# The causal triangle of the scores: a second matmul into PSUM in place of GpSimd's affine_select

## The chip, the cores and the metric

The kernel runs on one core of a Trainium2 chip. The metric is device time in microseconds (us), the median of several runs. The engines of the core are named as in the profile: PE (TensorE, matmuls; PEld is its weight load), DVE (VectorE), ACT (ScalarE), POOL (GpSimd) and SP (SyncE, here only DMA issue). Each engine runs its own instructions in the order written; semaphores tie them together.

## The reference, cut to what matters

Images are cut into patches and projected to tokens, joined with text tokens, passed through one attention layer of linear cost, and then through a block in which each of 4 heads has 4 "experts" (different queries, same keys and values) with causal softmax attention. The change touches the last of these:

```python
q = jnp.einsum('bnsd,neod->bneso', sx, wq)      # 16 batches, 4 heads, 4 experts, s=708, d=16
k = jnp.einsum('bnsd,nod->bnso', sx, wk)
v = jnp.einsum('bnsd,nod->bnso', sx, wv)
causal = jnp.where(jnp.tril(jnp.ones((s, s), bool)), 0.0, -jnp.inf).astype(x.dtype)
scores = jnp.einsum('bnesd,bntd->bnest', q, k) * d ** 0.5 + causal
att = jax.nn.softmax(scores, axis=-1)
qkv = jnp.einsum('bnest,bntd->bnesd', att, v)
```

A query sees the keys at its own place and before it. The rest of the block (gates over the experts, two layer norms, a small feed-forward, another gate) is computed per batch in many small instructions.

## The kernel before, in words

The 708 tokens make 6 tiles of 128 (the last has 68 rows). A first part handles tokens and the linear attention for pairs of batches. The main part then runs one iteration per batch. An iteration has 88 slots, 22 for each of the 4 heads, and every engine walks through the same slots in the same written order. In one iteration three batches are in work: batch `it` has its scores, exponentials and weighted sums (C), batch `it + 1` its row maxima (M), batch `it + 2` its projections (A), and batch `it - 1` its gates, norms and feed-forward (D1).

What a slot holds, as far as the change touches it:

- PE, `scores` (L1159 of the profile): one matmul of a key tile (128 keys as rows of the result) with the queries of one or more experts, into one of two PSUM banks in turn. The 22 units of a head are listed in `UNITS_S`: key tile j, first query, width, first expert, number of experts. Only queries from the key tile's own place on are computed. Of a unit that begins at `lo == j * P`, the first 128 queries (68 for the last tile) of each expert form the diagonal block; there, half of the scores belongs to keys that lie after the query.
- PE, `max_scores` (L1174): scores the other way round (queries as rows), for the row maxima of the next batch, into one of three other banks. On its diagonal blocks a second matmul (L1177) already adds a triangle of 0 and -1e30: `MASKB` as weights, the identity `IDB` broadcast over the experts as moving operand.
- ACT, `exponentials` (L630): waits for the semaphore `scores` and writes exp of the bank to the SBUF tile `PT[j]`.
- DVE, `maximum` (L811): the row maxima of the bank that `max_scores` filled. DVE also does most of the D1 and A work: norms (L855, L861, L864, L867), masks of zeros (L963), gates (L926 to L952), sums for the next batch (L893 to L905), the splitting of the maxima (L820 to L833).
- POOL, `mask` (L507): one slot after the last unit of key tile j, an `affine_select` sets the entries of `PT[j]`'s diagonal block that lie above the triangle to 0. Six of them in a head. POOL's other work in the slots: splits of the projections (L536, L538), gates (L547, L555), powers for the norms (L566), the output (L572, L577).
- PE, `weighted_sums` (L1197): from slots 12, 18, 24 and 27 of a head on, values times `PT[j]`, four experts in four column strips. It waits for the semaphore `masked` of its tile:

```python
if first_of_tile:
    pe.wait_ge(S("masked"), (b * HEADS + n) * TILES + j + 1)
```

A head has 14 units with a diagonal block: 8 with one expert (128 columns of diagonal), 4 with two experts (256), one with four (512), and one of the last tile with four (4 x 68 = 272).

Of the kernel before, what the change touches and what calls it, by code (L numbers as in the profile page):

```python
# [19 lines left out]
P = 128  # L20
# [6 lines left out]
TILES = -(-SEQ // P)  # L27
TAIL = SEQ - (TILES - 1) * P
PADDED = TILES * P
HEADS, EXPERTS, D = 4, 4, 16  # L30
# [92 lines left out]
UNITS_S = []  # L123
# [15 lines left out]
UNITS = len(UNITS_S)  # L139
assert UNITS == len(UNITS_M) == 22  # L140
SLOTS = HEADS * UNITS
# [11 lines left out]
LAST_UNIT = [max(u for u, x in enumerate(UNITS_S) if x[0] == j) for j in range(TILES)]  # L153
# [3 lines left out]
KDIM = PARTS * D  # L157
MROWS = 3

MASK_LAG, OT_AT, SEL_AT = 1, 27, 35  # L160

# [22 lines left out]
def rows(tile):  # L186
    return P if tile < TILES - 1 else TAIL


def build(nc, a, out):  # L190
    ctx = ExitStack()
    with ctx:
        signals = {}

        def S(name):

            if name not in signals:
                signals[name] = ctx.enter_context(nc.semaphore(name))
            return signals[name]

        def sb(name, shape, dt=F32, stack=ctx):
            return stack.enter_context(nc.sbuf_tensor(name, shape, dt))
# [4 lines left out]
        IDB = sb("IDB", [P, P], BF16)  # L207
        MASKB = sb("MASKB", [P, P], BF16)
# [15 lines left out]
        PS = ctx.enter_context(nc.psum_tensor("PS", [P, 8, BANK], F32))  # L224
# [37 lines left out]
        PT = [sb(f"PT{j}", [P, EXPERTS, SEQ - j * P]) for j in range(TILES)]  # L262
# [16 lines left out]
        QA = [sb(f"QA{p}", [P, HEADS * EXPERTS, SEQ], BF16) for p in range(2)]  # L279
        KA = [sb(f"KA{p}", [P, HEADS, SEQ], BF16) for p in range(2)]  # L280
# [52 lines left out]
        def apart(eng):  # L333


            eng.sem_inc(S("apart"), 1)
# [6 lines left out]
        def at_least(eng, name, value):  # L343

            if isinstance(value, int) and value <= 0:
                return
            if name in STEPS:
                done(eng, name, value)
            else:
                eng.wait_ge(S(name), value)  # L350

        def halves(width):

            return ((0, width // 2), (width // 2, width))

        S_BANKS, M_BANKS, PV_BANK, MISC = (0, 1), (2, 3, 4), 5, 7

        def ring_bank(banks, p, slot):


            return banks[(slot + (p if SLOTS % len(banks) else 0)) % len(banks)]

        def bank_left(banks, it, p, slot):

            ring = len(banks)
            if slot >= ring:
                return it * SLOTS + slot - ring + 1
            last = max(x for x in range(SLOTS) if ring_bank(banks, 1 - p, x) == ring_bank(banks, p, slot))
            return (it - 1) * SLOTS + last + 1
# [117 lines left out]
        def _(pool):  # L487
# [10 lines left out]
                    pool.wait_ge(S("cleared"), n + 1)  # L498

            def iteration(it, p, C, M, A, D1, prev_a, first, slots=range(SLOTS)):  # L500
                def mask(b, n, j):

                    r = rows(j)
                    units = [u for u, x in enumerate(UNITS_S) if x[0] == j and x[1] == j * P]
                    pool.wait_ge(S("exped"), b * SLOTS + n * UNITS + max(units) + 1)
                    apart(pool)
                    pool.affine_select(out=PT[j][0:r, :, 0:r], in_=PT[j][0:r, :, 0:r], pattern=[[0, EXPERTS], [1, r]],  # L507
                                       compare_op=ALU.is_ge, fill=0.0, base=0, channel_multiplier=-1
                                       ).then_inc(S("masked"), 1)

                for slot in slots:
                    if A:
                        b = it + 2
# [12 lines left out]
                        for idx, at in enumerate(PROJ_AT):  # L526
                            if slot == at + OUT_LAG + 3:
                                half, c = PROJ_HALF[idx // 2], idx % 2
                                lo, hi = halves(SEQ)[c]
# [11 lines left out]
                    if D1:  # L541
                        b = it - 1
# [24 lines left out]
                        if slot == SLOTS - 1:  # L567

                            done(pool, "fgate", b + 1)
                            if not first_out(it):  # L570
# [5 lines left out]
                            pool.wait_ge(S("out_gated"), b + 1)  # L576
                            pool.tensor_tensor(OUT[:, :, :], OUT[:, :, :], H[:, bass.ds(b, 1), :, :].rearrange("p o t e -> p (o t) e"),  # L577
                                               ALU.add).then_inc(S("out_made"), 1)
                    for n in range(-1, HEADS):
                        for j in range(TILES):  # L580
                            if slot == n * UNITS + LAST_UNIT[j] + MASK_LAG:
                                if n >= 0 and C:
                                    mask(it, n, j)
                                if n < 0 and D1:
                                    mask(it - 1, HEADS - 1, j)

            zeros = [(WKBD[:, :], 0.0), (WQBD[:, :], 0.0), (VOBD[:, :], 0.0), (GTB[:, :], 0.0), (KVW[:, :], 0.0),
                     (WV[:, :, :], 0.0), (WQ[E:P, :, :], 0.0), (WK[E:P, :], 0.0), (NEG_HALF, -0.5), (K2N[:, :, P:P + 1], 1.0),
# [25 lines left out]

            pool.wait_ge(S("h2_done"), PAIRS)
            schedule(pool, iteration)

        @block.scalar
# [515 lines left out]
        def _(pe):  # L1134
            last_taken = [None, 0]

            def iteration(it, p, C, M, A, D1, prev_a, first, slots=range(SLOTS)):
# [9 lines left out]
                def side(width):  # L1147
                    return PS[:, MISC, 0:width]

                def scores(slot):  # L1150

                    n, u = divmod(slot, UNITS)
                    j, lo, w, e0, ne = UNITS_S[u]
                    r = rows(j)
                    if slot % (SLOTS // 2) == 0:
                        pe.wait_ge(S(f"max_in{n // 2}"), 16 * (it + 1))
                    at_least(pe, "exped", bank_left(S_BANKS, it, p, slot))
                    h0 = n * EXPERTS + e0
                    pe.matmul(PS[0:r, ring_bank(S_BANKS, p, slot), 0:ne * w], KA[p][:, n, j * P:j * P + r],  # L1159
                              QA[p][:, h0:h0 + ne, lo:lo + w], start=True, stop=True).then_inc(S("scores"), 1)  # L1160

                def max_scores(b, q, slot):

# [18 lines left out]
                def weighted_sums(b, n, q, piece):  # L1182

                    _, j, lo, hi = PIECES[piece]
                    r = rows(j)
                    first_of_tile = piece == 0 or PIECES[piece - 1][1] != j
                    last_of_tile = piece == len(PIECES) - 1 or PIECES[piece + 1][1] != j
                    if first_of_tile:
                        pe.wait_ge(S("masked"), (b * HEADS + n) * TILES + j + 1)
                    if piece == 0:  # L1190
                        at_least(pe, "ot", b * HEADS + n)
                        if n == 0:
                            pe.wait_ge(S("va"), 2 * b + 2)
                    bank, at = divmod(lo, BANK)
                    of_bank = [x for x, (_, _, lo_x, _) in enumerate(PIECES) if lo_x // BANK == bank]
                    for e in range(EXPERTS):
                        mm = pe.matmul(PS[32 * e:32 * e + 32, PV_BANK + bank, at:at + hi - lo], VA[q][0:r, j, n, :],  # L1197
                                       PT[j][0:r, e, lo - j * P:hi - j * P], start=(piece == of_bank[0]),
                                       stop=(piece == of_bank[-1]))
                    if last_of_tile:  # L1200
                        mm.then_inc(S("summed"), 1)
# [28 lines left out]
                for slot in slots:  # L1230
                    if C:
                        if slot == 0:
                            pe.wait_ge(S("cleared"), CLEARS)
                        scores(slot)
# [4 lines left out]
                    for n in range(-1, HEADS):  # L1239
                        for piece, (at, *_) in enumerate(PIECES):  # L1240
                            if slot == n * UNITS + at:
                                if n >= 0 and C:
                                    weighted_sums(it, n, p, piece)
                                if n < 0 and D1:
                                    weighted_sums(it - 1, HEADS - 1, 1 - p, piece)
# [10 lines left out]
                    if A:  # L1256
                        b = it + 2
# [6 lines left out]
                        if slot == RESID_AT and known_first_heads(b):  # L1264
                            side_bank("resid", b + 1)
                            pe.wait_ge(S("xft"), 2 * b + 2)
                            for t in range(TILES):
                                mm = pe.matmul(side(TILES * D)[:, t * D:(t + 1) * D], XFT[p][0:E + 1, t * P:(t + 1) * P],
                                               HLT[:, b * D:(b + 1) * D], start=True, stop=True)
                            mm.then_inc(S("resid_psum"), 1)  # L1270
                        for idx, at in enumerate(PROJ_AT):
                            if slot == at:
                                half, c = PROJ_HALF[idx // 2], idx % 2
                                lo, hi = halves(SEQ)[c]
# [4 lines left out]
                                w = WQ[:, half, :] if half < 2 else WK[:, :]  # L1279
                                pe.matmul(side(hi - lo), w, XFT[p][:, lo:hi], start=True, stop=True).then_inc(S("proj"), 1)  # L1280
                    if M:
                        for c, at in enumerate(V_AT):
                            if slot == at:
                                b = it + 1
                                t0, t1 = ((0, TILES // 2), (TILES // 2, TILES))[c]
                                side_bank("va", 2 * b + c + 1)
                                for t in range(t0, t1):
                                    mm = pe.matmul(side(BANK)[:, (t - t0) * P:(t - t0 + 1) * P], XFT[1 - p][:, t * P:(t + 1) * P],
                                                   WV[:, :, :], start=True, stop=True)
                                mm.then_inc(S("v_psum"), 1)  # L1290
                    if D1:
                        b = it - 1
# [6 lines left out]
                        for c, at in enumerate(FC1_AT):  # L1299
                            if slot == at:  # L1300
                                lo, hi = halves(PADDED)[c]
# [3 lines left out]
                        if slot == FC2_AT:  # L1305
                            side_bank("fc2", b + 1)
                            pe.wait_ge(S("hxt"), 2 * b + 2)
                            for t in range(TILES):
                                mm = pe.matmul(side(TILES * E)[:, t * E:(t + 1) * E], HXT[:, t * P:(t + 1) * P], F2,  # L1309
                                               start=True, stop=True)  # L1310
# [7 lines left out]
                        if slot == FG_AT:  # L1318
                            side_bank("fg_logits", b + 1)
                            pe.wait_ge(S("fot"), 2 * b + 2)  # L1320
                            for t in range(TILES):
                                mm = pe.matmul(side(TILES * HEADS)[:, t * HEADS:(t + 1) * HEADS], FXT[:, t * P:(t + 1) * P], FGW,
                                               start=True, stop=True)
# [141 lines left out]
```

## Time and profile before

| | |
|---|---|
| median of 3 runs | 1642.63 us (1641.8 to 1645.17) |
| profiled execution | 1642.18 us, of which the span from first to last instruction is 1640.1 us |
| granted TensorE clock, mean over the span | 0.967 of full speed |
| busy: PE, DVE, ACT, POOL | 1422.0, 1301.0, 935.6, 717.5 us |
| matmuls | 12474 |

The busy time of PE counts matmuls with modelled ends, which overlap the next one, so 87% is not PE at its peak. What PE really takes for one matmul in a stream is read from the start of one to the start of the next.

### The profile page before, as it was taken

What the parts mean: (1) busy time and instruction counts of PE and PEld (TensorE: products, weight loads), DVE (VectorE), ACT (ScalarE), POOL (GpSimd) and SP (SyncE); (2) the same over time, 40 slices, a digit from 0 to 9 for tenths busy, and PEclk for the clock granted to TensorE, in tenths of its full rate; (3) what the DMA queues carried; (4) which work ended last, traced back from release to release, by engine and by line L of the source; (5) the groups of instructions that cost most, each with busy time, mean ns of one, the idle gap of its engine ahead of it and who ended that gap; (6) DMA issues with size and microseconds to landing.
All of it is one profiled execution on the core that took longest, in us unless ns stands there. A gap on an engine that the chain in (4) does not pass through costs nothing.

```text
span 1640.1 us, 33025 instructions
## 1 busy us (share of the span) xinstructions
PE 1422.0 (87%) x12474; PEld 817.1 (50%) x12474; DVE 1301.0 (79%) x2624; ACT 935.6 (57%) x2039; POOL 717.5 (44%) x838
## 2 busy tenths in 40 slices
PE   4996789989898989898999989898989898989852
PEld 3884345545454545454554545454545454544331
DVE  7673787888888898979898888888888989787332
ACT  1543146656565666666565666565656666665730
POOL 6343213344445454535445454444444545442432
PEclk7998799999999999999999999999999999999985
DMA  5202352223232222223232323232322222230000
GB/s 208 89 31 31 46 69 36 40 35 44 35 44 34 34 32 33 30 34 44 35 44 36 44 35 44 35 44 35 44 35 35 30 35 31 33 40 3 6 5 5
DMA packets 59638, 65.83 MB, mean 40 GB/s; under 512 B 20312, under 2 KB 58200, under 8 KB 58456
## 3 DMA queue, kind: packets, MB, share of 16 engines
q1 hardware_dynamic: 59048, 62.59, 25.9%
q8 instruction: 99, 1.62, 0.4%
q10 hardware_dynamic: 432, 1.13, 0.2%
q14 instruction: 59, 0.48, 0.1%
HBM read 13.31 MB, written 2.90 MB: 10 GB/s over the span
## 4 chain that ended last, share of the span: by engine, by line
PE 50%; DVE 31%; ACT 7%; issue 6%; POOL 5%; SPq 0%; POOLq 0%; ACTq 0%; DVEq 0%
PE PS L1197 12%; DVE NM L811 11%; PE PS L1159 9%; PE PS L1174 8%; PE PS L1209 4%; POOL S L566 4%; ACT PT L630 4%; PE PS L1227 2%; DVE NP L811 2%; DVE OT L840 2%; PE PS L1304 2%; PE PS L1177 2%; DVE Y L955 2%; PE PS L1309 1%; DVE YC L861 1%
## 5 line engine op out<-in xcount | busy, mean ns | idle before, releaser
L630 ACT ACTIVATE PT<-PS 128x392 f32<-128x392 f32 (+3 forms) x1408 | 689.9, 522 | 283.5 <-PE PS L1159 278.7
L811 DVE TENSOR_REDUCE NM<-PS 128x1 f32<-128x452 f32 (+4 forms) x1216 | 690.3, 587 | 164.7 <-PE PS L1174 105.6
L1174 PE MATMUL PS<-KA,QA 125*128 125x452 bf16 (+5 forms) x2048 | 490.7, 292 | 58.8 <-DVE NM L811 28.1
L1159 PE MATMUL PS<-QA,KA 128*128 128x392 bf16 (+3 forms) x1408 | 484.3, 346 | 64.4 <-ACT PT L630 57.6
L507 POOL TENSOR_SCALAR_AFFINE_SELECT PT<-PT 128x512 f32<-128x512 f32 (+1 forms) x384 | 248.3, 656 | 374.6 <-ACT PT L630 373.1
L1197 PE MATMUL PS<-PT,VA 128*32 128x196 f32 (+4 forms) x5120 | 305.9, 366 | 0.4 <-POOL PT L507 0.4
L1174 PEld LDWEIGHTS PS<-KA,QA 125*128 125x128 bf16 (+1 forms) x2048 | 181.5, 100 | 203.6 <-DVE NM L811 93.4
L1159 PEld LDWEIGHTS PS<-QA,KA 128*128 128x128 bf16 (+1 forms) x1408 | 143.8, 103 | 250.8 <-ACT PT L630 162.8
L1177 PE MATMUL PS<-MASKB,IDB 128*128 128x128 bf16 (+3 forms) x896 | 226.7, 253 | 0.0
L1197 PEld LDWEIGHTS PS<-PT,VA 128*32 128x32 f32 x5120 | 137.6, 109 | 151.5 <-issue 124.5
L566 POOL TENSOR_TENSOR S<-S,NEG_HALF 128x24 f32<-128x24 f32 x32 | 137.0, 4281 | 2.7
L811 DVE TENSOR_REDUCE NP<-PS 128x2 f32<-128x392 f32 (+1 forms) x192 | 113.6, 600 | 28.3 <-PE PS L1177 28.1
L1209 PEld LDWEIGHTS PS<-W3S,OT 128*128 128x128 f32 x768 | 102.5, 191 | 27.9 <-ACT NT L644 11.8
L1209 PE MATMUL PS<-W3S,OT 128*128 128x84 f32 x768 | 104.8, 273 | 8.1 <-ACT NT L644 4.7
L1177 PEld LDWEIGHTS PS<-MASKB,IDB 128*128 128x128 bf16 (+1 forms) x896 | 89.5, 100 | 31.0 <-issue 0.2
L679 ACT COPY QR<-PS 128x354 f32<-128x354 f32 x96 | 43.5, 453 | 61.9 <-PE PS L1280 61.9
L840 DVE TENSOR_TENSOR OT<-PS,MT 128x708 f32<-128x708 f32 x64 | 56.9, 889 | 14.8 <-PE PS L1197 12.3
L563 POOL TENSOR_SCALAR S<-S 128x24 f32<-128x24 f32 x32 | 6.7, 211 | 136.6 <-DVE S L858 136.6
L538 POOL TENSOR_TENSOR Q<-QR,Q 128x354 bf16<-128x354 f32 x64 | 63.3, 990 | 5.3
L536 POOL TENSOR_SCALAR Q<-QR 128x354 bf16<-128x354 f32 x64 | 39.5, 617 | 52.8 <-DVE QR L914 50.4
L555 POOL TENSOR_TENSOR MIXP<-RAW,S 128x384 f32<-128x384 f32 x64 | 52.5, 893 | 7.7 <-DVE S L952 6.6
L1280 PE MATMUL PS<-XFT,WQ 128*128 128x354 f32 x128 | 50.6, 477 | 1.1 <-ACT QR L679 1.1
(198 smaller groups left out, 1603.5 us busy)
## 6 DMA issues: line engine op xcount, KB each, us to landing
QA<-Q SPq DMA_DIRECT2D x192, 177.0 KB, 6.4
X<-in_x SPq DMA_DIRECT2D x8, 1176.0 KB, 7.1
KA<-K SPq DMA_DIRECT2D x128, 44.2 KB, 6.8
KA<-K2B SPq DMA_DIRECT2D x64, 44.2 KB, 7.0
MT<-MK SPq DMA_DIRECT2D x64, 44.2 KB, 4.4
out<-OUT SPq DMA_DIRECT2D x16, 160.0 KB
H<-in_txt SPq DMA_DIRECT2D x8, 256.0 KB, 7.4
QA<-NT SPq DMA_DIRECT2D x32, 33.2 KB
```

Source lines behind the costliest of these rows:

```text
L507: pool.affine_select(out=PT[j][0:r, :, 0:r], in_=PT[j][0:r, :, 0:r], pattern=[[0, EXPERTS], [1, r]], compare_op=ALU.is_ge, fill=0.0, base= ...
L538: pool.tensor_tensor(low, src, mid, ALU.subtract).then_inc(S("q3"), 1)
L555: pool.tensor_tensor(MIXP[:, k6, :, :].rearrange("p k d e -> p k e d"), RAW[:, n, :, 0:RAWC].rearrange("p t (e c) -> p t e c", e=EXPERTS)[ ...
L566: pool.tensor_tensor(S1[:, v + 1, :], S1[:, v, :], NEG_HALF, ALU.pow).then_inc(S(f"{name}_rstd"), 1)
L630: act.activation(PT[j][0:r, e0:e0 + ne, lo - j * P:lo - j * P + w], PS[0:r, ring_bank(S_BANKS, p, slot), 0:ne * w].rearrange("p (e w) -> p ...
L811: dve.tensor_reduce(dst, PS[0:r, ring_bank(M_BANKS, 1 - p, slot), 0:ne * w].rearrange("p (e w) -> p e w", e=ne), AX.X, ALU.max, negate=Tru ...
L840: stage(dve.tensor_tensor(OT[:, 0:SEQ], PS[:, PV_BANK:PV_BANK + 2, :].rearrange("p a w -> p (a w)")[:, 0:SEQ], MT[q][:, n, :], ALU.mult), ...
L1159: pe.matmul(PS[0:r, ring_bank(S_BANKS, p, slot), 0:ne * w], KA[p][:, n, j * P:j * P + r], QA[p][:, h0:h0 + ne, lo:lo + w], start=True, sto ...
L1174: mm = pe.matmul(bank[:, e * w:(e + 1) * w], QA[q][0:P - MROWS, n * EXPERTS + e0 + e, s0:s0 + r], KA[q][0:P - MROWS, n, lo:lo + w], start= ...
L1177: mm = pe.matmul(bank.rearrange("p (e w) -> p e w", e=ne)[:, :, w - r:w], IDB[:, 0:r], MASKB[:, 0:r].rearrange("p (e w) -> p e w", e=1).br ...
L1197: mm = pe.matmul(PS[32 * e:32 * e + 32, PV_BANK + bank, at:at + hi - lo], VA[q][0:r, j, n, :], PT[j][0:r, e, lo - j * P:hi - j * P], start ...
L1209: mm = pe.matmul(side(TILES * SELC)[:, t * SELC:(t + 1) * SELC], OT[:, t * P:(t + 1) * P], SEL[:, n, :], start=True, stop=True)
```

## The change

A diagonal unit of `scores` no longer ends its accumulation with the first matmul. A second one adds `MASKB` transposed (0 or -1e30) to the first 128 (or 68) columns of each expert in the same bank, and the semaphore `scores` is raised by that one. The exponentials of the masked entries are then 0. `affine_select` and the semaphore `masked` are gone, and `weighted_sums` waits for the last exponential of its tile instead. `MASKB` and `IDB` are in SBUF already.

```diff
-MASK_LAG, OT_AT, SEL_AT = 1, 27, 35
+OT_AT, SEL_AT = 27, 35
...
             def iteration(it, p, C, M, A, D1, prev_a, first, slots=range(SLOTS)):
-                def mask(b, n, j):
-
-                    r = rows(j)
-                    units = [u for u, x in enumerate(UNITS_S) if x[0] == j and x[1] == j * P]
-                    pool.wait_ge(S("exped"), b * SLOTS + n * UNITS + max(units) + 1)
-                    apart(pool)
-                    pool.affine_select(out=PT[j][0:r, :, 0:r], in_=PT[j][0:r, :, 0:r], pattern=[[0, EXPERTS], [1, r]],
-                                       compare_op=ALU.is_ge, fill=0.0, base=0, channel_multiplier=-1
-                                       ).then_inc(S("masked"), 1)
-
...
-                    for n in range(-1, HEADS):
-                        for j in range(TILES):
-                            if slot == n * UNITS + LAST_UNIT[j] + MASK_LAG:
-                                if n >= 0 and C:
-                                    mask(it, n, j)
-                                if n < 0 and D1:
-                                    mask(it - 1, HEADS - 1, j)
...
-                    pe.matmul(PS[0:r, ring_bank(S_BANKS, p, slot), 0:ne * w], KA[p][:, n, j * P:j * P + r],
-                              QA[p][:, h0:h0 + ne, lo:lo + w], start=True, stop=True).then_inc(S("scores"), 1)
+                    bank = PS[0:r, ring_bank(S_BANKS, p, slot), 0:ne * w]
+                    diagonal = lo == j * P
+                    mm = pe.matmul(bank, KA[p][:, n, j * P:j * P + r], QA[p][:, h0:h0 + ne, lo:lo + w], start=True, stop=not diagonal)
+                    if diagonal:
+                        mm = pe.matmul(bank.rearrange("p (e w) -> p e w", e=ne)[:, :, 0:r], MASKB[0:r, 0:r],
+                                       IDB[0:r, 0:r].rearrange("p (e w) -> p e w", e=1).broadcast_to((r, ne, r)),
+                                       start=False, stop=True)
+                    mm.then_inc(S("scores"), 1)
...
-                        pe.wait_ge(S("masked"), (b * HEADS + n) * TILES + j + 1)
+                        pe.wait_ge(S("exped"), b * SLOTS + n * UNITS + LAST_UNIT[j] + 1)
```

## Rows read from the trace of the kernel before

**Rows 1.** The page: PE's busy time, then the chain by engine and line.
```profile
PE 1422.0 (87%) x12474; PEld 817.1 (50%) x12474; DVE 1301.0 (79%) x2624; ACT 935.6 (57%) x2039; POOL 717.5 (44%) x838
...
PE 50%; DVE 31%; ACT 7%; issue 6%; POOL 5%; SPq 0%; POOLq 0%; ACTq 0%; DVEq 0%
PE PS L1197 12%; DVE NM L811 11%; PE PS L1159 9%; PE PS L1174 8%; PE PS L1209 4%; POOL S L566 4%; ACT PT L630 4%; PE PS L1227 2%; DVE NP L811 2%; DVE OT L840 2%; PE PS L1304 2%; PE PS L1177 2%; DVE Y L955 2%; PE PS L1309 1%; DVE YC L861 1%
```

**Rows 2.** Waits, whole span: who <- for whom, us in total, times, longest.
```profile
POOL PT L507 <- ACT PT L630: 373.1, 158, 6.7
ACT PT L630 <- PE PS L1159: 278.7, 335, 5.5
```

**Rows 3.** Waits of PE's matmuls alone, whole span.
```profile
PE PS L1197 <- POOL PT L507: 0.4, 1, 0.4
```

**Rows 4.** Instruction groups by shape, PE: count | busy us, mean ns | idle before.
```profile
L1177 PE MATMUL PS<-MASKB,IDB 128*128 128x128 bf16 x512 | 113.1, 221 | 0.0
...
L1177 PE MATMUL PS<-MASKB,IDB 128*128 128x256 bf16 x256 | 70.5, 276 | 0.0
...
L1177 PE MATMUL PS<-MASKB,IDB 128*128 128x512 bf16 x64 | 24.9, 389 | 0.0
...
L1177 PE MATMUL PS<-MASKB,IDB 128*68 128x272 bf16 x64 | 18.1, 284 | 0.0
```

**Rows 5.** Timeline, three places: start, us, engine, line, shape, [idle before].
```profile
800.50 0.28 PE L1177 MATMUL PS<-MASKB,IDB 128*68 128x272 bf16 x1
...
800.62 0.38 PE L1159 MATMUL PS<-QA,KA 128*128 128x512 bf16 x1
...
804.75 0.22 PE L1177 MATMUL PS<-MASKB,IDB 128*128 128x128 bf16 x1
...
804.81 0.33 PE L1159 MATMUL PS<-QA,KA 128*128 128x392 bf16 x1
...
1486.79 0.38 PE L1177 MATMUL PS<-MASKB,IDB 128*128 128x512 bf16 x1
1487.01 0.38 PE L1159 MATMUL PS<-QA,KA 128*128 128x512 bf16 x1
```

**Rows 6.** The page: weight loads of the same line, count | busy us, mean ns.
```profile
L1177 PEld LDWEIGHTS PS<-MASKB,IDB 128*128 128x128 bf16 (+1 forms) x896 | 89.5, 100 | 31.0 <-issue 0.2
```

**Rows 7.** Timeline at 863 us: GpSimd's mask and VectorE's norm.
```profile
863.14 1.54 POOL L507 TENSOR_SCALAR_AFFINE_SELECT PT<-PT 128x512 f32<-128x512 f32 x2
...
863.21 0.98 DVE L861 TENSOR_TENSOR YC<-YC,S 128x384 f32<-128x384 f32 x1
```

**Rows 8.** VectorE by line: count, ns min/median/max, first and last start.
```profile
L861 DVE TENSOR_TENSOR YC<-YC,S x32: 557/836/979, 341.0 to 1626.3; 128x384 f32<-128x384 f32 x32
...
L963 DVE TENSOR_SCALAR FM<-FX x16: 346/790/791, 345.0 to 1607.5; 128x384 bf16<-128x384 f32 x16
...
L932 DVE TENSOR_TENSOR S<-S,W3S x16: 258/586/586, 317.6 to 1590.7; 128x96 f32<-128x96 f32 x16
...
L896 DVE TENSOR_SCALAR S<-S x16: 154/161/1426, 86.3 to 1347.9; 128x6 f32<-128x6 f32 x16
...
L905 DVE TENSOR_TENSOR AN<-AC,S x16: 549/977/984, 113.7 to 1353.5; 128x384 f32<-128x384 f32 x16
...
L820 DVE TENSOR_TENSOR NM<-NM,NP x32: 156/481/685, 200.4 to 1515.1; 128x16 f32<-128x16 f32 x32
...
L824 DVE CAST NB<-NM x32: 170/398/853, 201.7 to 1515.3; 128x48 bf16<-128x48 f32 x32
```

**Rows 9.** The chain in order of time, one iteration: start, us, what.
```profile
863.21 0.98 DVE YC L861
...
867.26 0.71 DVE FM L963
...
912.63 0.52 DVE S L896
...
927.87 0.59 DVE S L932
```

## The prediction

> **What bounds the kernel now.** I read the page first. PE is the busiest engine, and the chain of work that ended last runs half of its time through PE and 31% through DVE; GpSimd has 5%, and that is its power for the norms (L566), not the mask, which is not among the lines of the chain [rows 1]. So the kernel has no single bound: it changes hands between PE and DVE, and what a microsecond on either is worth depends on whose stretch it falls in.
>
> Then I read the waits. The mask waits for ACT's exponentials 373.1 us in all, that is, GpSimd is early and has time [rows 2]. The other way round, PE's weighted sums waited for a mask once, 0.4 us [rows 3]. The reader is to see that the dependence which the change cuts is not one that anybody waits for. ACT waited 278.7 us for scores [rows 2]: it is not the bound.
>
> Last I read the chain piece by piece through one iteration, and the timeline beside its DVE pieces: some of them are much longer there than the same instruction elsewhere, and a mask runs beside them. Their rows come below.
>
> **What is added on PE.** The row maxima already use the same triangle in the same way, so the added matmuls have their price in the trace. A head has 8 diagonal units of 128 columns, 4 of 256, one of 512 and one of 272; over 64 heads that is 512, 256, 64 and 64 matmuls, the very counts of L1177 [rows 4]. Their busy times add up to 226.7 us, but these ends overlap what follows. From start to start, the 128-column one holds PE 0.06 us, the 272-column one 0.12 us and the 512-column one 0.22 us [rows 5]; for 256 columns I take 0.11 us, an estimate just under the 272-column row. A weight load takes 0.10 us as a mean [rows 6], more than the 0.06 us from start to start, so it runs beside other matmuls; I take it as hidden here too. One head then costs 8 x 0.06 + 4 x 0.11 + 0.22 + 0.12 = 1.26 us, and 64 heads 81 us of PE time.
>
> How much of this reaches the end? From below, nothing would if every added matmul fell into a wait; but the chain spends 50% in PE, and there PE waits for nothing. From above, all 81 us, if PE bounded everything. The added matmul stands between a score matmul and its exponential, so the chain pays for it where it runs through PE (50%) and where it runs from a score matmul through ACT's exponential (L630, 4%) [rows 1]. The diagonal units are spread over the slots, so I take 54%: 0.54 x 81 = 44 us. In the other 46% the cover is DVE's work: PE there waits for a bank that DVE has not yet emptied. Where that cover is gone, the rest of the 81 us is paid too.
>
> A rule of the Trainium skill speaks against the change harder than this: "TensorEngine Tiling (Array Packing)", section Instruction Overhead, gives each matmul some 60 cycles of overhead. By it, 128 columns would take 188 cycles, an estimate of 78 ns at 2.4 GHz, and the 896 matmuls 22 us more in all. By it the sum would be 0.54 x 22 = 12 us larger, 1680 us. The trace does not agree: 0.06 us from start to start [rows 5].
>
> **What is removed from POOL.** 384 affine_selects. Their own time and their waits are worth nothing directly, since PE's wait for them is 0.4 us in all [rows 3]. But they cost DVE something. At 863.14 us two masks run, and the norm's multiply L861, which starts at 863.21, takes 0.98 us [rows 7]; its shortest is 0.557 us [rows 8]. It is the same with other DVE instructions that stand beside masks: L963 takes 0.790 us as a median and 0.346 at the shortest, L932 0.586 and 0.258 [rows 8]. DVE is held up by the mask.
>
> The Trainium skill has this in "SBUF — State Buffer", section Who interferes with whom: a DVE instruction with two SBUF inputs, or in a two-port mode, and a GpSimd instruction that reads SBUF exclude each other, and a tensor_reduce is never affected. The trace agrees as far as L861 and L932 go, which have two SBUF inputs. By the same rule GpSimd's other work excludes DVE just as well, so work that moves forward into the place of the masks could bring back some of the loss; that is the second rival below.
>
> On the path this counts where such an instruction lies in the chain. In one iteration these are L861 (0.98 us), L963 (0.71), L896 (0.52) and L932 (0.59) [rows 9]. Against their shortest times they lose 0.42, 0.36, 0.36 and 0.33 us. L861 is there once per batch (of its two calls per batch one is long and one short: the median 0.836 lies between the two), so 16 x 0.42 = 6.7 us; L963 16 x 0.36 = 5.8; L932 16 x 0.33 = 5.3; L896 has a median of 0.161, so fewer than half of its calls are held up, and I take 6 x 0.36 = 2.2. That is 20 us; the first and last batches overlap less, so I take 19 us. The lower bound is 0: another GpSimd instruction may hold DVE as long. For the upper bound I add lines that lie off the chain or that stand beside other GpSimd work in the places I looked at, the longest of each against its shortest: L905 16 x 0.44 = 7, L820 32 x 0.53 = 17, L824 32 x 0.68 = 22 [rows 8]: 20 + 46 = 66 us. I take the low value, since of these lines nothing says that a mask on the path holds them.
>
> **What moves.** The wait of the weighted sums goes from the mask to the last exponential of the tile, which comes earlier; worth the 0.4 us at most. ACT's exponential on a diagonal unit starts 0.06 to 0.22 us later; behind it on ACT stand the copies of the projections, for which PE waits, but ACT's own 278.7 us of waiting [rows 2] cover this outside the 4% already counted. POOL's powers for the norms are not brought forward: the longest of them starts as soon as DVE's sum is there. No DMA and no queue is touched.
>
> **The sum.** 44 - 19 = +25 us on the profiled execution's 1642.18 us, 1667 us; the median of the runs is 0.45 us above that execution, so 1668 us. A change under 0.2% (3.3 us) can't be told from none.
>
> **The rivals.**
>
> 1. *DVE's relief outweighs PE's cost* (the other side). Place: the DVE stretches of the chain, 31% [rows 1]. For it: DVE loses up to 66 us beside GpSimd, not only the 19 counted, if the masks are what holds it everywhere. Against it: in PE's stretches an earlier DVE is worth nothing. It decides where the relief on the path exceeds PE's 44 us; at the full bound it is 44 - 66 = -22 us, 1620 us, and half way there, at 55 us, -11, 1631 us, which I take for it. Chance 0.10.
> 2. *The relief does not come*: the GpSimd work that stood behind the masks (L536, L538, L555) runs into the same DVE instructions. Then +44 us, 1687 us. For it: these read SBUF as well. Against: GpSimd is 44% busy [rows 1], and the masks are what lies at those places. Chance 0.18.
> 3. *PE becomes the bound throughout*: 81 - 19 = +62 us, 1705 us. For it: PE is 87% busy [rows 1]; against: in the DVE stretches it waits. Chance 0.05.
> 4. *Nothing to be seen*: PE's matmuls fall into its waits so well that only some 19 us are paid, and the relief cancels them: 1643 us. For it: 46% of the chain lies elsewhere than in PE and the exponentials; against: the 50% that lie in PE [rows 1]. Chance 0.07.
> 5. *A larger price of a matmul*: the next weight load does not fit behind the added matmul. A load takes 0.10 us and the short matmul 0.06 [rows 5, 6], so up to 0.04 us more for each of 896, 36 us, of which 54% is 19 us: +44 us, 1687 us (with the relief counted). Against it: the triangle of the maxima is followed by a load too, and stays at 0.06. Chance 0.03.
>
> My forecast itself has 0.57, with its own range of 1656 to 1680 us.
>
> **How the numbers follow.** The predicted time is the forecast's, 1668 us. The range takes in rival 4 below and rivals 2 and 5 above: 1642 to 1694 us leaves out rivals 1 and 3, 0.15, and what lies beyond the others' own spread. Faster by over 0.2%: rival 1, 0.10. Within 0.2%: rival 4, 0.07. Slower: the rest, 0.83.
>
> **What would show each step.** In the profile after, score lines should have 896 matmuls more, of the shapes of L1177, and 0.06, 0.12 and 0.22 us from start to start in a stream. L861, L963 and L932 should come down to about 0.56, 0.35 and 0.26 us as medians; if they stay, rival 2 is right. L820 and L824 tell which of their loss was the mask's. PE's share of the chain should rise above 50% and DVE's fall under 31%. PE's waits for DVE and ACT should shrink; if they vanish, rival 3 is right. The prediction fails if the time is under 1646 us, which would mean that the added matmuls cost less than half of what the chain says, or that DVE's relief is worth twice the count.

## The result, and the profile after

The changed kernel takes 1650.28 us as a median of five runs (1648.7 to 1650.73) against 1642.63: a ratio of 1.0045, 95% interval 1.0031 to 1.0058. It is slower by 7.7 us. The sign, and the range, are as forecast; the amount is not: +25 us was predicted. The granted TensorE clock is 0.968 of full speed as a mean over the span, and was 0.967, so it has no part in this.

The page of the profiled execution (1650.14 us, of which the span is 1648.1): busy time of the engines, the chain by engine, and the added matmul among the costliest groups.

```profile
PE 1472.4 (89%) x13292; PEld 883.8 (54%) x13370; DVE 1270.1 (77%) x2624; ACT 949.6 (58%) x2039; POOL 469.3 (28%) x454
...
PE 63%; DVE 21%; ACT 9%; issue 6%; POOL 1%; SPq 0%; POOLq 0%; ACTq 0%; DVEq 0%
...
L1146 PE MATMUL PS<-IDB,MASKB 128*128 128x128 bf16 (+3 forms) x896 | 223.2, 249 | 6.8 <-issue 2.9
```

Against [rows 1], PE's busy time is up by 50 us, though 896 matmuls with 223 us of modelled time came in: 78 matmul records are missing here, and the modelled ends overlap. DVE's busy time is down by 30.9 us without one instruction less. In the chain PE went from 50% to 63% and DVE from 31% to 21%; in microseconds that is +218 and -162, far more than anything that the change can have put there or taken away. Where two engines run nearly level, the chain books the whole stretch to the one that is a little later, and here many stretches changed hands.

The timeline at two places in a stream of matmuls, after: start, duration, engine and line.

```profile
908.43 0.38 PE L1146 MATMUL PS<-IDB,MASKB 128*128 128x512 bf16 x1
908.64 0.38 PE L1163 MATMUL PS<-KA,QA 125*128 125x512 bf16 x1
...
915.07 0.22 PE L1146 MATMUL PS<-IDB,MASKB 128*128 128x128 bf16 x1
915.13 0.33 PE L1163 MATMUL PS<-KA,QA 125*128 125x196 bf16 x2
```

From start to start the added matmul takes 0.21 us with 512 columns and 0.06 us with 128. The price of one is as read from [rows 5].

VectorE by line, after: count, ns min/median/max, first and last start. Each line has a number 17 lower than in [rows 8].

```profile
L844 DVE TENSOR_TENSOR YC<-YC,S x32: 548/559/857, 344.5 to 1634.3; 128x384 f32<-128x384 f32 x32
L946 DVE TENSOR_SCALAR FM<-FX x16: 343/346/360, 348.0 to 1615.5; 128x384 bf16<-128x384 f32 x16
L915 DVE TENSOR_TENSOR S<-S,W3S x16: 257/258/259, 321.3 to 1598.7; 128x96 f32<-128x96 f32 x16
L888 DVE TENSOR_TENSOR AN<-AC,S x16: 550/557/560, 112.3 to 1360.3; 128x384 f32<-128x384 f32 x16
L803 DVE TENSOR_TENSOR NM<-NM,NP x32: 155/166/681, 200.9 to 1523.5; 128x16 f32<-128x16 f32 x32
L807 DVE CAST NB<-NM x32: 168/254/841, 202.2 to 1523.8; 128x48 bf16<-128x48 f32 x32
```

The norm's multiply, the zero mask and the gate are at 0.559, 0.346 and 0.258 us, as the prediction asked for. But three lines that it had left out of the sum came down too: 0.977 to 0.557 us (L888), 0.481 to 0.166 (L803), 0.398 to 0.254 (L807). The last two run twice per batch: the first call falls, from 0.48 to 0.16 and from 0.39 to 0.17 us, and the second stays at 0.68 and 0.73 us, so that their medians lie between the calls.

### The profile page after: what moved, and what is told of

It is laid out like the page before. It is cut to its first block, busy times and chain, and to the rows that moved or that the text cites. A ratio compares the mean times of both kernels' runs of the same rounds, so it can differ in the third digit from the quotient of the medians.

```text
span 1648.1 us, 33970 instructions
## 1 busy us (share of the span) xinstructions
PE 1472.4 (89%) x13292; PEld 883.8 (54%) x13370; DVE 1270.1 (77%) x2624; ACT 949.6 (58%) x2039; POOL 469.3 (28%) x454
## 4 chain that ended last, share of the span: by engine, by line
PE 63%; DVE 21%; ACT 9%; issue 6%; POOL 1%; SPq 0%; POOLq 0%; ACTq 0%; DVEq 0%
PE PS L1186 15%; PE PS L1144 11%; PE PS L1163 9%; DVE NM L794 7%; ACT PT L613 6%; PE PS L1198 4%; PE PS L1146 3%; PE PS L1216 2%; PE PS L1166 2%; PE PS L1269 2%; PE PS L1293 2%; DVE Y L938 2%; PE PS L1277 1%; PE PS L1298 1%; PE PS L1311 1%
## 5 line engine op out<-in xcount | busy, mean ns | idle before, releaser
L613 ACT ACTIVATE PT<-PS 128x392 f32<-128x392 f32 (+3 forms) x1408 | 703.1, 522 | 291.9 <-PE PS L1146 203.8
L1144 PE MATMUL PS<-QA,KA 128*128 128x392 bf16 (+2 forms) x1330 | 454.6, 344 | 46.0 <-ACT PT L613 32.5
L1163 PEld LDWEIGHTS PS<-KA,QA 125*128 125x128 bf16 (+1 forms) x2048 | 177.2, 100 | 172.9 <-DVE NM L794 67.4
L1146 PE MATMUL PS<-IDB,MASKB 128*128 128x128 bf16 (+3 forms) x896 | 223.2, 249 | 6.8 <-issue 2.9
L556 POOL TENSOR_TENSOR S<-S,NEG_HALF 128x24 f32<-128x24 f32 x32 | 137.0, 4281 | 2.7
L1146 PEld LDWEIGHTS PS<-IDB,MASKB 128*128 128x128 bf16 (+1 forms) x896 | 88.2, 98 | 34.6 <-issue 17.1
L526 POOL TENSOR_SCALAR Q<-QR 128x354 bf16<-128x354 f32 x64 | 33.9, 529 | 125.7 <-DVE QR L897 124.3
L562 POOL TENSOR_TENSOR OUT<-FO,S 128x384 f32<-128x384 f32 x16 | 13.4, 838 | 164.4 <-DVE S L986 164.4
```

The costliest lines, as they stand in the source:

```text
L556: pool.tensor_tensor(S1[:, v + 1, :], S1[:, v, :], NEG_HALF, ALU.pow).then_inc(S(f"{name}_rstd"), 1)
L613: act.activation(PT[j][0:r, e0:e0 + ne, lo - j * P:lo - j * P + w], PS[0:r, ring_bank(S_BANKS, p, slot), 0:ne * w].rearrange("p (e w) -> p ...
L1144: mm = pe.matmul(bank, KA[p][:, n, j * P:j * P + r], QA[p][:, h0:h0 + ne, lo:lo + w], start=True, stop=not diagonal)
L1146: mm = pe.matmul(bank.rearrange("p (e w) -> p e w", e=ne)[:, :, 0:r], MASKB[0:r, 0:r], IDB[0:r, 0:r].rearrange("p (e w) -> p e w", e=1).br ...
L1163: mm = pe.matmul(bank[:, e * w:(e + 1) * w], QA[q][0:P - MROWS, n * EXPERTS + e0 + e, s0:s0 + r], KA[q][0:P - MROWS, n, lo:lo + w], start= ...
```

## The experiments

All medians stand beside runs of the kernel before on the same chip (1642.09, 1642.55 or 1642.41 us), in five rounds each. The question is how +25 became +7.7. **Theory A**: PE's 44 us were right, and DVE's relief is larger, 36 us. **Theory B**: the relief of 19 us was right, and PE pays only 27. **Theory C**: each term is right alone, and the two do not add up. Each edit is cut to what matters and is shown against the kernel nearest to it, which need not be the one before.

**Both: the kernel before, with the second matmul added and GpSimd's masks kept.**

```diff
-                    pe.matmul(PS[...], KA[...], QA[...], start=True, stop=True).then_inc(S("scores"), 1)
+                    diagonal = lo == j * P
+                    mm = pe.matmul(bank, KA[...], QA[...], start=True, stop=not diagonal)
+                    if diagonal:
+                        mm = pe.matmul(bank..., MASKB[0:r, 0:r], IDB..., start=False, stop=True)
+                    mm.then_inc(S("scores"), 1)
```

> PE's term alone: the second matmul is added and GpSimd's mask stays, with its wait. Theory A (PE's term of 44 us was right, DVE's relief was sized too small, it is about 36 us): 1642.6 + 44 = 1687 us, between 1680 and 1692. Theory B (the relief of 19 us was right, and the added matmuls cost the path only some 27 us): 1670 us, between 1664 and 1674. Theory C (the two terms depend on each other): as A here, but as B in the run without either mask.

Measured: 1674.44 us, 1.0197 (1.0182 to 1.0213), +32.3 us. The matmuls cost less than A's 44 and more than B's 27.

**Neither: the kernel before without the masks, and with the weighted sums waiting for the exponentials.**

```diff
-                    pool.affine_select(out=PT[j][0:r, :, 0:r], ...).then_inc(S("masked"), 1)
...
-                        pe.wait_ge(S("masked"), (b * HEADS + n) * TILES + j + 1)
+                        pe.wait_ge(S("exped"), b * SLOTS + n * UNITS + LAST_UNIT[j] + 1)
```

> The relief alone: no second matmul, no GpSimd mask, weighted sums wait for the exponentials; this leaves the causal mask out on the diagonal blocks. Theory A: 1642.6 - 36 = 1607 us, between 1602 and 1612. Theory B: 1642.6 - 19 = 1624 us, between 1619 and 1629. Theory C: 1624 us here and 1687 us with both masks, so that the two do not add up to the 8 us measured.

Measured: 1616.22 us, 0.9844 (0.9829 to 0.9859), -25.9 us. The relief too lies between the two. 32.3 - 25.9 = +6.4, and the whole change measured +7.7: the parts add up within 1.3 us, less than the width of either interval, and Theory C falls. A and B are each half right: PE's term was too large by 12 us, and DVE's relief too small by 7.

**Write only: a memset in place of the affine_select, at the same place and with the same waits.** GpSimd then writes the same block and reads nothing.

```diff
-                    pool.affine_select(out=PT[j][0:r, :, 0:r], in_=PT[j][0:r, :, 0:r], ...).then_inc(S("masked"), 1)
+                    pool.memset(PT[j][0:r, :, 0:r], 1.0).then_inc(S("masked"), 1)
```

> GpSimd's mask is replaced by a memset of the same block, with the same waits and the same place in its queue: it writes SBUF but reads nothing (the causal mask is left out; the diagonal blocks become ones). If DVE is held up because the mask reads SBUF, the time is that of the run without either mask, 1602 to 1629 us, and the norm's multiply and the zero mask of the norm go back to 0.56 and 0.35 us as medians. If what counts is that the mask holds up GpSimd's own queue, so that its other work falls later onto DVE, the time stays within 1638 to 1647 us, as before. In between, both count.

Measured: 1620.6 us, 0.987 (0.9853 to 0.9886), -21.5 us, most of what leaving the masks out gives (25.9), though GpSimd's instructions, their places and their waits are all still there. So the greater part of the relief comes from GpSimd no longer reading SBUF there, and not from its queue being free (the memset is also a little shorter, 0.525 us against 0.634 as a median; what this alone gives was not tried). The timeline shows two places where the missing 4.4 us can lie (GpSimd and VectorE around one norm; lines are 2 lower than before):

```profile
851.76 1.00 POOL L507 MEMSET PT<- 128x512 f32 x2
851.86 0.56 DVE L859 TENSOR_TENSOR YC<-YC,S 128x384 f32<-128x384 f32 x1
...
853.79 1.22 POOL L536 TENSOR_TENSOR Q<-QR,Q 128x354 bf16<-128x354 f32 x1
...
854.57 0.48 DVE L818 TENSOR_TENSOR NM<-NM,NP 128x16 f32<-128x16 f32 x1
854.96 0.78 POOL L507 MEMSET PT<- 128x512 f32 x2
...
855.41 0.55 DVE L961 TENSOR_SCALAR FM<-FX 128x384 bf16<-128x384 f32 x1
```

The norm (L859, two SBUF inputs) runs beside the memsets in 0.56 us. The zero mask (L961, one SBUF input, f32 to bf16) takes 0.55 us there, between its 0.79 of before and the 0.346 that it has without masks: it was expected to be back at its shortest, and that was wrong. And the step of the maxima (L818) stays at 0.48 us, for the memsets still hold back GpSimd's split of the projections (L536), and that meets it. The Trainium skill has these differences in "SBUF — State Buffer", section Who interferes with whom: two SBUF inputs contend with a GpSimd instruction that reads, not with one that only writes, while a tensor_scalar in a two-port mode contends with GpSimd's use of the shared ports. The trace agrees with the first, 0.56 us, and the 0.55 us of the zero mask fit the second.

An instruction that only writes is not free for every neighbour, though. The second cast of the maxima in a batch (L822, which is L824 before) takes 1.45 us beside the output's addition and then the memsets, and ends with them; before it takes 0.72:

```profile
898.63 1.45 DVE L822 CAST NB<-NM 128x48 bf16<-128x48 f32 x1
...
899.25 0.78 POOL L507 MEMSET PT<- 128x512 f32 x2
```

**A mixture: the matmul for the second head alone, GpSimd's mask for the other three; and the reverse.**

```diff
+def by_matmul(n, j):
+    return n == 1          # the reverse: n != 1
...
-                    diagonal = lo == j * P
+                    diagonal = lo == j * P and by_matmul(n, j)
```

> A mixture: in the second of the four heads the triangle is added by the matmul and GpSimd's masks are gone, the other three keep GpSimd's mask. In that head, DVE sets the pace of the chain for most of the slots, and in the slot-by-slot comparison of before and after about 1.2 us per batch are won there. Theory A: the 20 us of added PE time stay hidden there and the relief is 16 x 1.2 = 19 us: 1624 us, between 1618 and 1630. Rival (cost and relief are spread evenly over the heads): a quarter of 44 and of 36 us, 1642.6 + 11 - 9 = 1645 us, between 1641 and 1648.

Measured: 1626.39 us, 0.9906 (0.9891 to 0.9921), -15.7 us. This beats both kernels.

> The complement of the mixture: the second head keeps GpSimd's mask, the other three get the matmul. If cost and relief of the heads just add up, the whole change (+7.7 us) less the mixture (-15.7 us) leaves +23 us: 1665 us, between 1661 and 1669, and the first norm of a batch stays held up by masks of the second head. Rival: the relief comes from whichever masks stand in the same slots as the norm, not from those of the second head that come late: then this kernel has most of the relief too, 1650 to 1656 us.

Measured: 1666.0 us, 1.0139 (1.0125 to 1.0153), +23.4 us, which is what the whole change has over the mixture: 7.7 + 15.7. Of the 25.9 us of relief, 18 lie in one head of four: 15.7, and the 2.7 that the matmul costs in this head (below). VectorE by line in the mixture shows why (numbers 8 higher than before):

```profile
L869 DVE TENSOR_TENSOR YC<-YC,S x32: 557/559/972, 341.0 to 1610.1; 128x384 f32<-128x384 f32 x32
L971 DVE TENSOR_SCALAR FM<-FX x16: 343/346/360, 344.4 to 1591.3; 128x384 bf16<-128x384 f32 x16
L828 DVE TENSOR_TENSOR NM<-NM,NP x32: 155/164/686, 200.0 to 1499.7; 128x16 f32<-128x16 f32 x32
L940 DVE TENSOR_TENSOR S<-S,W3S x16: 258/587/590, 317.8 to 1574.5; 128x96 f32<-128x96 f32 x16
L913 DVE TENSOR_TENSOR AN<-AC,S x16: 550/978/984, 113.5 to 1339.4; 128x384 f32<-128x384 f32 x16
```

The norm, the zero mask and the step of the maxima are free; the gate (0.587) and the sums' scaling (0.978) are still held up, by other heads' masks: in the reverse kernel these two are free, at 0.257 and 0.559 us as medians, and the first three are held (0.854, 0.792 and 0.476).

**The matmul twice: the kernel after, with the mask matmul issued two times.**

```diff
+                        for again in range(2):
-                        mm = pe.matmul(bank..., MASKB[0:r, 0:r], IDB..., start=False, stop=True)
+                            mm = pe.matmul(bank..., MASKB[0:r, 0:r], IDB..., start=False, stop=again == 1)
```

> The changed kernel with the triangle added twice, so the same 81 us of PE time a second time, with nothing taken away. If the chain's shares price it (63% in PE and 9% in ACT after the change), it is about 1650 + 0.7 x 81 = 1707 us, between 1700 and 1711. If a share of the chain overstates by the same factor as the first time (32 us measured where 44 were worked out), 1650 + 0.7 x 0.73 x 81 = 1691 us, between 1684 and 1698. If waits still cover as much as for the first 81 us, 1682 us.

Measured: 1688.88 us, 1.0283 (1.0269 to 1.0297), 38.6 us over the kernel after. The first 81 us of matmuls cost 32, the second 39, which is the second of the three expectations: the cover gets used up, but slowly.

**Only the later masks of the second head by matmul** (key tiles 3 to 5).

```diff
-    return n == 1
+    return n == 1 and j >= 3
```

> The mixture cut down: only the last three key tiles of the second head are masked by the matmul, the ones whose GpSimd mask queues behind the 4.2 us power of the norm. If those late masks are what holds up DVE, the time is that of the mixture, 1624 to 1629 us. If the first three masks of the head carry the loss, 1638 to 1643 us.

Measured: 1636.33 us, 0.9961 (0.9949 to 0.9974), -6.2 us: between the two expectations. The early and the late masks of this head both count.

**The second head, and the fourth head's later masks too.**

```diff
-    return n == 1
+    return n == 1 or (n == 3 and j >= 3)
```

> The mixture plus the last three key tiles of the fourth head. Those masks run after the two output instructions of GpSimd, in the first slots of the next batch, where DVE splits the maxima; without any mask 0.5 us per batch was won there. PE pays about 0.4 us per batch for it in a stretch where it has no waits, from the run with both masks. So 1626 us within 4 us; under 1620 us if the relief is the larger, over 1630 us if PE's cost is.

Measured: 1628.81 us, 0.9916 (0.9902 to 0.9929): -13.7 us, where the second head alone gave -15.7. The difference lies inside the intervals of the two, so these three masks give nothing more that can be told from noise.

**The price of the matmul by place: the kernel before, masks kept, with the second matmul in one head alone.**

```diff
-                    diagonal = lo == j * P
+                    diagonal = lo == j * P and n == 0          # and n == 1; and n == 3
```

> GpSimd's masks all stay; the second matmul is added in the first head alone, a quarter of the 81 us. As the prediction had it, with the diagonal units spread over the chain, every head pays 0.54 x 20 = 11 us: 1653 us. By the slots of the run with both masks, the first head pays about 0.3 us per batch, 5 to 6 us: 1648 us, between 1645 and 1650.

> The same in the second head alone. Spread evenly: 1653 us. By the slots: 0.24 us per batch, 4 to 5 us: 1647 us, between 1644 and 1649. It also tells whether the mixture with that head won because the matmul costs little there or because its masks cost much: the mixture is 15.7 us under the kernel before.

> The same in the fourth head alone. Spread evenly: 1653 us. By the slots: 1.0 us per batch, 80% of what is added, 15 to 16 us: 1658 us, between 1655 and 1661.

Measured: first head 1649.78 us, 1.0044 (1.0032 to 1.0057), +7.4; second head 1645.13 us, 1.0017 (1.0008 to 1.0026), +2.7; fourth head 1652.07 us, 1.0058 (1.0046 to 1.0071), +9.7. Each head has the same matmuls, 81 / 4 = 20 us of them, and pays 36%, 13% and 48% of that. The first two came where the chain by slots had put them; the fourth missed its 1655 to 1661 and is near what an even spread gives, 1653. The third head was not run alone; if the four add up, 32.3 - 19.8 = 12.5 us are left for it.

## Why the prediction was right and wrong

**The price of one added matmul** (0.06, 0.11, 0.22 us, 81 us in all) and the hidden weight load stood: over all 896 in the trace after, the medians from start to start are 0.056, 0.108 and 0.215 us, and 0.118 for the 272 columns, 78 us in all. Rival 5, a larger price, falls with them.

**PE's share on the path is the first step that failed**: "The diagonal units are spread over the slots, so I take 54%". 32.3 of 81 us were paid, 40%. The units are spread over the slots, but not over the chain: 54% is a share of the span's time, and the chain passes through the places of the added matmuls less often than that. Followed back step by step in the trace of the kernel before, it passes through 325 of the 896 diagonal score matmuls. What the change adds behind these comes to 32.2 of the 78 us: 11.3, 3.3, 6.9 and 10.7 us in the four heads. The chain by line in the first head of one iteration (821.3 to 840.5 us), and in the second (840.5 to 863.3) all its pieces of score matmuls and one of GpSimd:

```profile
by line: PE PS L1197 23.3%; PE PS L1159 22.1%; PE PS L1174 18.7%; PE PS L1288 8.3%; PE PS L1209 6.6%; PE PS L1177 5.3%; DVE NM L811 3.6%; issue 3.1%; ACT PT L630 2.6%; DVE S L929 2.4%; PE PS L1227 2.3%; PE PS L1221 2.2%; ACT VA L698 0.1%
...
843.04 0.39 PE PS L1159
...
845.16 0.34 PE PS L1159
...
846.17 0.34 PE PS L1159
...
859.01 4.18 POOL S L566
```

Of the 14 diagonal units of this second head, the chain passes through two (at 843.04 and 845.16). [Rows 1] had a nearer figure than 54%, too: L1177, the same matmuls in the same number, has 2% of the chain, some 33 us. The count by place is a forecast and no law. In the total it agrees with the 32.3 us more closely than in the heads run alone, 7.4, 2.7 and 9.7 us, and part of that is luck. For the second 81 us it gives 46 us in the kernel after, where 38.6 were measured. DVE's instructions meet GpSimd's at other times once matmuls are added (with the first head alone, L896 takes some 0.6 us in one call, and before in six). That can explain the difference in the heads, but it was not tried.

What lies off the chain falls into waits. The waits of PE's weight loads for ACT's and DVE's banks show it, in the kernel before (us in total, times, longest):

```profile
PEld PS L1159 <- ACT PT L630: 162.8, 346, 1.3
...
PEld PS L1174 <- DVE NM L811: 93.4, 233, 1.2
...
PEld PS L1174 <- DVE NP L811: 34.4, 68, 1.9
```

and in the kernel with both:

```profile
PEld PS L1161 <- ACT PT L630: 136.2, 305, 1.3
...
PEld PS L1180 <- DVE NM L811: 84.2, 194, 1.2
...
PEld PS L1180 <- DVE NP L811: 19.5, 36, 1.6
```

They fell from 290.6 to 239.9 us, by 51; 81 - 32 = 49 us is what was not paid. The two numbers need not be the same, since a load can wait beside a running matmul, but they show where the matmuls went. That the waits shrink and do not vanish is also what refutes rival 3. The chain of the kernel with both, by engine, shows besides that the engines run nearly level:

```profile
PE 59%; DVE 26%; ACT 8%; issue 6%; POOL 2%; SPq 0%; POOLq 0%; ACTq 0%; DVEq 0%
```

With 32 us more in all, PE's part of the chain grew by 167 us (59% of a span of 1672.7 against 50% of 1640.1). A chain that moves so much for so little holds many near ties. And the price goes by place, from 13 to 48% in the heads that were run alone: the cheapest is the second, where the chain lies mostly in DVE and in GpSimd's power (L566, above).

**DVE's relief is the second**: 19 us predicted, 25.9 measured. The four named instructions behaved as said; rival 2 falls, and the relief did not reach rival 1's 44 us. The failed words are "I take the low value, since of these lines nothing says that a mask on the path holds them". One of them, L820, stands on the path, in the very stretch of [rows 9]. The chain there, before (start, us, what; L861 and L963 of [rows 9] are its neighbours):

```profile
866.35 0.48 DVE NM L820
...
868.45 0.32 DVE NB L824
```

and GpSimd and VectorE on the timeline, before; the masks of [rows 7] have just run:

```profile
864.76 0.72 POOL L536 TENSOR_SCALAR Q<-QR 128x354 bf16<-128x354 f32 x1
...
865.57 1.23 POOL L538 TENSOR_TENSOR Q<-QR,Q 128x354 bf16<-128x354 f32 x1
...
866.35 0.48 DVE L820 TENSOR_TENSOR NM<-NM,NP 128x16 f32<-128x16 f32 x1
866.74 1.51 POOL L507 TENSOR_SCALAR_AFFINE_SELECT PT<-PT 128x512 f32<-128x512 f32 x2
```

It is indeed not a mask that holds L820 (0.48 us) but the split of the projections, L538. But L538 is there because two masks stand ahead of it in GpSimd's queue. The same stretch after the change:

```profile
864.13 4.17 POOL L556 TENSOR_TENSOR S<-S,NEG_HALF 128x24 f32<-128x24 f32 x1
...
868.33 0.56 DVE L844 TENSOR_TENSOR YC<-YC,S 128x384 f32<-128x384 f32 x1
868.59 0.65 POOL L526 TENSOR_SCALAR Q<-QR 128x354 bf16<-128x354 f32 x1 [0.29 <-DVE QR L897]
...
869.32 1.22 POOL L528 TENSOR_TENSOR Q<-QR,Q 128x354 bf16<-128x354 f32 x1
...
870.23 0.74 DVE L850 TENSOR_TENSOR FX<-YC,W3S 128x384 f32<-128x384 f32 x1
...
871.24 0.16 DVE L803 TENSOR_TENSOR NM<-NM,NP 128x16 f32<-128x16 f32 x1
...
872.50 0.17 DVE L807 CAST NB<-NM 128x48 bf16<-128x48 f32 x1
```

The split now starts 0.3 us after the norm's multiply instead of 1.5 us, has ended by 870.5, and the step of the maxima takes 0.16 us. That this queueing is the cause is shown for L820 by the write-only masks, which read nothing and leave it at 0.48 us, and by the mixture, in which the second head's masks alone are gone and its median is 0.164. For L824 it is not shown: with the write-only masks, too, its first call is back at 0.17 us.

The prediction thought of the work behind the masks only as something that could move into their place and cost more (rival 2). Mostly it moved out of the way, but on one line that rival 2 does not name its mechanism came true: before, the split starts just behind the norm's third step (L867, L850 after); now it starts ahead of it, and the step takes 0.74 instead of 0.54 us. And one more line came down that the prediction does not have, the zero mask of the projections (L919, L902 after). Both lines, before and in the kernel with neither mask nor matmul:

```profile
L867 DVE TENSOR_TENSOR FX<-YC,W3S x16: 540/543/870, 343.3 to 1606.9; 128x384 f32<-128x384 f32 x16
L919 DVE TENSOR_SCALAR MK<-QR x32: 342/447/1845, 138.2 to 1372.7; 64x354 uint8<-64x354 f32 x32
...
L850 DVE TENSOR_TENSOR FX<-YC,W3S x16: 550/734/741, 343.8 to 1582.0; 128x384 f32<-128x384 f32 x16
L902 DVE TENSOR_SCALAR MK<-QR x32: 343/345/451, 137.6 to 1352.6; 64x354 uint8<-64x354 f32 x32
```

To size the lines, take the calls that stand in the chain before, and for each the difference to its length in the kernel with neither. The four named lines give 18.1 us, so the 19 were well counted. L820, L824 and L919 add 4.2, 2.9 and 3.2 us, and L867 takes 2.5 back: 26 us, against 25.9 measured. This is an estimate, and the close agreement is partly luck: by the same count over all of DVE's calls the write-only masks give 12 us, and 21.5 were measured. What is measured is that the term was 7 us too small, and that the memsets, which leave L820 held, miss 4.4 us of the relief; how the 7 us divide among the lines that were left out stays open.

**POOL's 5% of the chain** [rows 1] are 1% after, though the power (L556) still takes 4.17 us: one more tie that changed hands, not a gain.

**The rivals.** Nothing to be seen (1643) came nearest in time. It was right that PE pays less than its share of the chain, but 32 us are not the 19 that it needed, and the ratio's interval, 1.0031 to 1.0058, lies above 1.

## What to carry to other kernels

The share that an engine has of the chain is no price for work added to it: follow the chain to the places where the addition lands, and price only those that it passes through, then try the addition in one place at a time. An instruction on an in-order queue costs its neighbours twice, by what it contends for and by what it delays into other collisions, so taking it away is priced from the whole queue behind it, with what moves out of a collision and what moves into one. Where a replacement costs and saves by place, split it: with one head of four by matmul this kernel takes 1626.39 us, 0.9906 (0.9891 to 0.9921) of the time before, while all four make it slower.

## What the runs showed of the hardware that was not expected

In the two pairs below, the instruction that starts first keeps its length and the other is stretched, and a twentieth of a microsecond turns it round. The second norm of a batch, before (timeline):

```profile
894.34 0.56 DVE L861 TENSOR_TENSOR YC<-YC,S 128x384 f32<-128x384 f32 x1
894.39 0.86 POOL L536 TENSOR_SCALAR Q<-QR 128x354 bf16<-128x354 f32 x1
```

and after:

```profile
899.01 0.50 POOL L526 TENSOR_SCALAR Q<-QR 128x354 bf16<-128x354 f32 x1
899.06 0.85 DVE L844 TENSOR_TENSOR YC<-YC,S 128x384 f32<-128x384 f32 x1
```

Before, the norm starts 0.05 us ahead and takes 0.56 us, and GpSimd's copy is stretched from 0.50 to 0.86. After, GpSimd starts 0.05 us ahead, and the norm takes 0.85. So part of what the added matmuls cost is paid on DVE: with both in the kernel its busy time is 1308.1 us against 1301.0 [rows 1], and with the matmul in the fourth head alone this second norm is already held. How much of these 7 us reaches the end was not tried. The Trainium skill, "SBUF — State Buffer", section Who interferes with whom, has it that the order of issue decides who blocks; the trace agrees in these two pairs, though the later one is stretched by 0.36 and 0.29 us only, and not stopped for the other's whole length of 0.56 and 0.50 us.
